# A one-layer vision tower with a two-level mixture of experts: pages of 64 rows handed out as experts need them, static block loads, LayerNorms by ln and exp, and ScalarE issuing the last stores

## The diff under test

Slots in `x_dram` come in pages of 64 rows that any expert can own. In each batch an expert gets as many new pages as its count needs beyond those it has; the pages are numbered in the order in which the batches open them. The slot of a row is its rank plus a shift of its expert, worked out on VectorE for every batch from the totals (a matmul in each batch, and a fourth matmul into the rank). `x_dram` shrinks to 13,568 rows. The whole of it is filled beforehand by four DMAs, issued by SyncE at pairs 20, 24, 28 and 32 of attention, and GpSimd waits for them before its first scatter. Each expert tile is then one static load of 128 rows; only the experts of its two pages still come from a table. Both LayerNorms take Ln and then Exp with a factor of -0.5 on ScalarE, in place of Sqrt there and a reciprocal on VectorE, and ScalarE's table is loaded at the start. In the last stage ScalarE issues the stores and SyncE only the loads.

```diff
-CAP = TILES * P
-FILL = EXPERTS * CAP
+FILLS = 4
+ROUND = float(1 << 29)
...
+            pages = x_dram.rearrange("(j p) c -> p j c", p=HALF)
+
+            def fill_pages(k):
+                n = HALVES // FILLS
+                sp.dma_start(pages[:, k * n:(k + 1) * n], fill[:, :].unsqueeze(1).to_broadcast([HALF, n, ROW])
+                             ).then_inc(S["filled"], 16)
+
             for p in range(PAIRS):
                 sp.wait_ge(S["score_mm"], p + 1)
                 if p % QUAD == QUAD - 1 and p // QUAD + 2 < GROUPS_OF_IMAGES:
                     load_bias(p // QUAD + 2)
+                if p % QUAD == QUAD - 1 and p > PAIRS // 2:
+                    fill_pages(p // QUAD - FILLS)
...
-            sp.wait_ge(S["counts_known"], 1)
-            fill_rows(sp)
...
-            sp.wait_ge(S["tiles_known"], 1)
-            sp.wait_ge(S["spare_filled"], 16)
-            sp.wait_ge(S["filled"], 16 * EXPERTS)
             for b in (len(batches) - 2, len(batches) - 1):
                 sp.wait_ge(dispatched[b % 2], 16 * sent(b))
+            sp.wait_ge(S["tiles_known"], 1)
             for j in range(EXPERT_TILES):
                 slot = j % RING
                 if j >= RING:
                     sp.wait_ge(y_scattered[slot], j // RING * 16)
-                if j % (AT_ONCE // 2) == 0:
-                    n = min(AT_ONCE, (EXPERT_TILES - j) * 2)
-                    first = numbers(sp, tile_base, j * 2, n, FILL * ROW_BYTES)
-                for x in range(2):
-                    row = first[j % (AT_ONCE // 2) * 2 + x]
-                    sp.dma_start(xg[x * HALF:(x + 1) * HALF, slot].bitcast(U8), rows_at(row)).then_inc(x_got[slot], 16)
+                sp.dma_start(xg[:, slot], x_dram[j * P:(j + 1) * P]).then_inc(x_got[slot], 16)
...
-            for i in range(TILES):
-                n = P if i < TILES - 1 else LAST
-                sp.wait_ge(S["acc_done"], i + 1)
-                sp.dma_start(rows[i * P:i * P + n], h_tok[0:n, i]).then_inc(out_stored[i % 2], 16)
-                if i + GOT < TILES:
-
-                    sp.wait_ge(S["pair_added"], i + 1)
-                    load_y(i + GOT)
-            sp.wait_ge(out_stored[0], 16 * (TILES // 2 + 1))
-            sp.wait_ge(out_stored[1], 16 * (TILES // 2))
+            for i in range(TILES - GOT):
+
+                sp.wait_ge(S["pair_added"], i + 1)
+                load_y(i + GOT)
...
+            pool.wait_ge(S["filled"], 16 * FILLS)
...
+            s.preload_act_table_set("natural_log_exp_and_others")
...
-                    s.activation(spread[:, 1 - r], bank[3][:, 0:GT], ACT.Sqrt, bias=eps[:, :]).then_inc(S["spread_done"], 1)
+                    s.activation(spread[:, 1 - r], bank[3][:, 0:GT], ACT.Ln, bias=eps[:, :]).then_inc(S["logged"], 1)
+                    act.wait_ge(S["logged"], i)
+                    s.activation(inv[:, 1 - r], spread[:, 1 - r], ACT.Exp, scale=-0.5).then_inc(S["inv_done"], 1)
...
-                        s.activation(sd2[:, (i - 1) % 2:(i - 1) % 2 + 1], moments[:, (i - 1) % 2, 1:2], ACT.Sqrt,
-                                     bias=eps[:, :]).then_inc(S["sd_done"], 1)
+                        q = slice((i - 1) % 2, (i - 1) % 2 + 1)
+                        s.activation(sd2[:, q], moments[:, (i - 1) % 2, 1:2], ACT.Ln, bias=eps[:, :]).then_inc(S["logged"], 1)
+                        act.wait_ge(S["logged"], GROUPS_OF_IMAGES + i)
+                        s.activation(rstd2[:, q], sd2[:, q], ACT.Exp, scale=-0.5).then_inc(S["rstd_done"], 1)
...
+            rows_out = out.rearrange("b s d -> (b s) d")
+            for i in range(TILES):
+                n = P if i < TILES - 1 else LAST
+                act.wait_ge(S["acc_done"], i + 1)
+                act.dma_start(rows_out[i * P:i * P + n], h_tok[0:n, i]).then_inc(out_stored[i % 2], 16)
+            act.wait_ge(out_stored[0], 16 * (TILES // 2 + 1))
+            act.wait_ge(out_stored[1], 16 * (TILES // 2))
...
+                t.matmul(bank[7][:, 0:EXPERTS], ones_b[:, :], carry[:, b % 2], start=True, stop=True).then_inc(S["totals_mm"], 1)
                 rank = bank[6][:, 0:n * EXPERTS]
                 t.matmul(rank, ones_b[:, :], seen_sum[:, :, 0:n].rearrange("p e i -> p i e"), start=True, stop=False)
                 t.matmul(rank, not_earlier[:, :], seen[:, :, 0:n].rearrange("p e i -> p i e"), start=False, stop=False)
                 t.matmul(rank, ones_b[:, :], carry[:, (b - 1) % 2].unsqueeze(1).to_broadcast([P, n, EXPERTS]),
+                         start=False, stop=False)
+                t.matmul(rank, less[:, :], limit[:, (b - 1) % 2].unsqueeze(1).to_broadcast([P, n, EXPERTS]),
...
-                    dve.wait_ge(S["spread_done"], i + 1)
-
-                    dve.wait_ge(S["xn_done"], i)
-                    v.reciprocal(inv, spread[:, 1 - r]).then_inc(S["inv_done"], 1)
                     dve.wait_ge(S["inv_done"], i + 1)
...
-                    if i0 <= i - 1:
-                        dve.wait_ge(S["sd_done"], i)
-                        v.reciprocal(rstd2[:, q:q + 1], sd2[:, q:q + 1]).then_inc(S["rstd_done"], 1)
...
-                le = lowest[:, 1, :, 0:2 * n].rearrange("p b (i a) -> p i a b", a=2)
-                lg = lowest[:, 0, :, 0:n].rearrange("p a i -> p i a")
-                pl = [place[:, c, 0:n].rearrange("p i (a b) -> p i a b", a=2) for c in range(2)]
-                link(v.tensor_scalar(pl[0], le, float(CAP), float((NG + 1) * NE * CAP), ALU.mult, ALU.add))
-                for k in range(2):
-                    last = v.scalar_tensor_tensor(out=pl[0][:, :, :, k], in0=lg, scalar=float(NE * CAP), in1=pl[0][:, :, :, k],
-                                                  op0=ALU.mult, op1=ALU.add)
-                link(last)
+
+
+                dve.wait_ge(S["totals_mm"], b + 1)
+                link(v.tensor_scalar(rounded, bank[7][:, 0:EXPERTS], HALF / 2 - 0.5, ROUND, ALU.add, ALU.add))
+                v.tensor_scalar(limit[:, b % 2], rounded, ROUND, None, ALU.subtract)
+                link(v.scalar_tensor_tensor(out=new, in0=rounded, scalar=ROUND, in1=limit[:, (b - 1) % 2],
+                                            op0=ALU.subtract, op1=ALU.subtract))
+                link(v.tensor_tensor_scan(page_end[:, b], ones_f[:, :], new,
+                                          page_end[:, b - 1, EXPERTS - 1:EXPERTS] if b else 0.0, ALU.mult, ALU.add))
+                link(v.tensor_tensor(shift, page_end[:, b], new, ALU.subtract))
+                v.scalar_tensor_tensor(out=later, in0=new, scalar=0.0, in1=page_end[:, b], op0=ALU.is_gt, op1=ALU.mult)
+                link(v.tensor_tensor(shift, shift, opened[:, (b - 1) % 2], ALU.subtract))
+                v.tensor_tensor(opened[:, b % 2], opened[:, (b - 1) % 2], later, ALU.max)
...
-                if i1 == TILES:
-                    dve.wait_ge(S["totals_mm"], 1)
-                    link(v.scalar_tensor_tensor(out=cmp[0:1, 0], in0=expert_no[0:1, :], scalar=float(CAP),
-                                                in1=bank[5][0:1, 0:EXPERTS], op0=ALU.mult, op1=ALU.add))
-                    v.tensor_scalar(fill_base, cmp[0:1, 0], float(ROW_BYTES), None, ALU.mult).then_inc(S["counts_known"], 1)
                 dve.wait_ge(S["rank_mm"], b + 1)
-                rank = bank[6][:, 0:n * EXPERTS].rearrange("p (i g e) -> p i g e", g=NG, e=NE)
+                rank = bank[6][:, 0:n * EXPERTS].rearrange("p (i e) -> p i e", e=EXPERTS)
+                sp_ = spot[:, 0:n]
+                link(v.scalar_tensor_tensor(out=sp_, in0=rank, scalar=0.0,
+                                            in1=shift.unsqueeze(1).to_broadcast([P, n, EXPERTS]), op0=ALU.is_ge, op1=ALU.mult))
+                link(v.tensor_tensor(sp_, sp_, rank, ALU.add))
+                link(v.tensor_tensor(sp_, sp_, opened[:, (b - 1) % 2].unsqueeze(1).to_broadcast([P, n, EXPERTS]), ALU.add))
+                sp_ = sp_.rearrange("p i (g e) -> p i g e", g=NG)
                 for a in range(2):
-                    link(v.tensor_tensor(pr, rank, hot1[a].unsqueeze(3).to_broadcast([P, n, NG, NE]), ALU.mult))
+                    link(v.tensor_tensor(pr, sp_, hot1[a].unsqueeze(3).to_broadcast([P, n, NG, NE]), ALU.mult))
                     link(v.tensor_reduce(ti[:, :, a], pr.rearrange("p i g e -> p i e g"), AX.X, ALU.add))
                 for k in range(2):
                     link(v.tensor_tensor(tx, ti, hot2[k], ALU.mult))
-                    link(v.tensor_reduce(pl[1][:, :, :, k], tx, AX.X, ALU.add))
-                v.tensor_tensor(pos_i[:, i0:i1], place[:, 0, 0:n], place[:, 1, 0:n], ALU.add).then_inc(S["slots_ready"], 1)
+                    last = v.tensor_reduce(place[:, 0:n].rearrange("p i (a b) -> p i a b", a=2)[:, :, :, k], tx, AX.X, ALU.add)
+                    link(last)
+                v.tensor_copy(pos_i[:, i0:i1], place[:, 0:n]).then_inc(S["slots_ready"], 1)
...
-            link(v.tensor_scalar(count_i, bank[5][:, 0:EXPERTS], float(HALF - 1), None, ALU.add))
```

(92 more changed lines are left out.)

## The program it belongs to

```python
# x: (64, 3, 96, 96); D = 128, 36 patches of 16x16 and one class token per image: 64 * 37 = 2368 tokens
h = patches @ w + b                                  # 768 -> 128
h = concat(cls_tok, h)
xn = layernorm(h)                                    # (x - mean) / sqrt(var + 1e-5)
q, k, v = xn @ Wq.T, xn @ Wk.T, xn @ Wv.T            # 8 heads of 16 for v
scores = einsum('bld,hd,bsd->bhls', q, mixing, k) + (xn @ Wb.T).T
h = h + softmax(scores / 4) @ v, heads joined, @ Wd.T + bd
xt = layernorm(h)
c1 = softmax of the 2 largest of xt @ g1 (8 groups)
c2 = softmax of the 2 largest of xt @ g2[g] (8 experts in each group)
y_ge = relu(xt @ W1[g, e] + b1[g, e]) @ W2[g, e] + b2[g, e]     # 128 -> 256 -> 128, 64 experts
h = h + sum over the 2 groups and 2 experts each of c1 * c2 * y_ge
```

## Where the time went without the edit

| | |
|---|---|
| time, median of 3 runs | 491.89 us (487.72 to 492.35) |
| the profiled execution | 494.57 us, its span 492.8 us |
| busy in the span | PE 330.2, DVE 307.8, ACT 208.9, POOL 263.6 us |
| chain that ended last | SPq 38%, PE 30%, DVE 12%, issue 7% |
| of it, line 425 (block loads) | 26% |
| of it, line 332 (fill) | 7% |
| reciprocal of the first LayerNorm, line 916, 8 times | 2.00 us each |
| a table load of ScalarE, at 18.45 and at 150.68 us | 1.28 us each |
| last stage: first load issued, last VectorE instruction | 461.38 and 483.89 us |

### Profiler output for the unedited kernel

The page is one execution under the profiler, slowest core; times in us unless marked ns, Lnnn a source line. Parts: engine busy times, 40 slices in busy tenths (PEclk is TensorE's granted clock), DMA queues, the critical chain, the costliest instruction groups (busy, mean ns, idle before and its releaser), DMA issues.

```text
span 492.8 us, 12274 instructions
## 1 busy us (share of the span) xinstructions
PE 330.2 (67%) x4129; PEld 232.7 (47%) x4129; DVE 307.8 (62%) x926; ACT 208.9 (42%) x758; POOL 263.6 (53%) x306
## 2 busy tenths in 40 slices
PE   3999789999985052260237739997979889898000
PEld 2666367777763031030014427775756667676000
DVE  0344456666654987869751128887878787786261
ACT  1344355555544152150013316665656566665000
POOL 5075774444400047477777606766566666675441
PEclk9999999999995555555555559999999999998655
DMA  8800019776600001011334352333333232321491
GB/s 321 315 5 4 3 27 371 214 214 204 188 1 0 0 24 54 32 49 49 88 96 102 89 205 62 85 88 77 80 86 77 73 83 77 81 67 30 146 306 42
DMA packets 41481, 50.72 MB, mean 103 GB/s; under 512 B 10797, under 2 KB 31186, under 8 KB 41424
## 3 DMA queue, kind: packets, MB, share of 16 engines
q1 hardware_dynamic: 35600, 40.19, 27.8%
q0 software_dynamic: 5824, 9.80, 6.2%
HBM read 36.67 MB, written 15.36 MB: 106 GB/s over the span
## 4 chain that ended last, share of the span: by engine, by line
SPq 38%; PE 30%; DVE 12%; issue 7%; DMA 4%; ACT 4%; POOL 3%; POOLq 0%; DVEq 0%; ACTq 0%
SPq L425 26%; SPq L332 7%; PE bank L720 5%; SPq L322 4%; DMA arena<-y_dram 3%; PE bank L768 3%; PE bank L820 3%; PE bank L776 3%; PE bank L790 3%; PE bank L804 3%; PE bank L798 2%; PE bank L782 1%; DVE arena L1018 1%; ACT arena L657 1%; DVE arena L1025 1%
## 5 line engine op out<-in xcount | busy, mean ns | idle before, releaser
L567 POOL DMA_INDIRECT y_dram<-arena x106 | 106.9, 1009 | 71.9 <-ACT arena L700 42.1
L690 ACT ACTIVATE arena<-bank,arena 128x64 f32<-128x64 f32 x318 | 76.8, 312 | 69.2 <-PE bank L878 67.2
L1143 DVE COPY arena<-w 128x514 f32 x212 | 88.5, 459 | 27.0 <-PE bank L890 16.2
L878 PE MATMUL bank<-arena 128*64 128x64 f32 x1696 | 74.2, 231 | 1.2 <-DVE arena L1147 1.1
L558 POOL DMA_INDIRECT x_dram<-arena x48 | 47.0, 980 | 42.7 <-DVE arena L1080 28.4
L878 PEld LDWEIGHTS bank<-arena 128*64 128x64 f32 x1696 | 59.4, 140 | 14.9 <-DVE arena L1147 2.1
L890 PE MATMUL bank<-arena 128*64 128x128 f32 x848 | 65.9, 277 | 0.3 <-ACT arena L690 0.3
L521 POOL TENSOR_TENSOR arena<-arena,wp 128x592 f32<-128x592 f32 x32 | 38.1, 1192 | 35.6 <-PE bank L782 35.5
L871 PE MATMUL bank<-ident,arena 128*128 128x128 f32 x106 | 35.4, 335 | 27.6 <-DMA arena<-x_dram 27.4
L890 PEld LDWEIGHTS bank<-arena 128*64 128x64 f32 x848 | 45.8, 140 | 0.6 <-ACT arena L690 0.6
L700 ACT ACTIVATE arena<-bank,arena 128x128 f32<-128x128 f32 x106 | 40.0, 377 | 1.3 <-PE bank L890 1.0
(11 more groups left out here) (172 smaller groups left out, 591.2 us busy)
## 6 DMA issues: line engine op xcount, KB each, us to landing
w<-w_in SPq DMA_DIRECT2D x32, 514.0 KB, 4.3
w<-patches_in SPq DMA_DIRECT2D x8, 864.0 KB, 5.3
arena<-x_dram SPq DMA_DIRECT2D x212, 32.5 KB
arena<-y_dram SPq DMA_DIRECT2D x18, 256.0 KB, 3.8
x_dram<-fill SPq DMA_DIRECT2D x65, 32.5 KB, 4.3
y_dram<-arena POOLq DMA_INDIRECT x106
out<-arena SPq DMA_DIRECT2D x18, 64.0 KB, 3.3
x_dram<-arena POOLq DMA_INDIRECT x48
```

The source lines that it names most:

```text
L567: g.indirect_dma_start(y_dram, bass.IndirectOffsetOnAxis(xg[:, slot, D:D + 1].bitcast(I32), 0), y_sb[:, slot], None, bounds_check=PICKED - ...
L690: last = s.activation(hidT[:, k % 2, half, x * HALF:(x + 1) * HALF], bank[2 + k % 2][:, col:col + HALF], ACT.Relu, bias=w_now[:, k % 3, x, ...
L878: last = t.matmul(out_[c * HALF:(c + 1) * HALF, col:col + HALF], w_now[:, k % 3, x, half * P + c * HALF:half * P + (c + 1) * HALF], xgT[:, ...
L1143: v.tensor_copy(w_now[:, j % 3, x], w[:, ds(e[x] * W_COLS, W_COLS)])
```

## Measured

Run time went down by 4.4%.

The changed kernel took 469.38 us (median of 4 runs, 469.2 to 470.85) against 491.51 us for the kernel before, measured beside it: a ratio of 0.9563, 95% interval 0.9513 to 0.9613, or 4.4% faster. The span of the profiled execution fell from 492.8 to 469.0 us. The profiled execution before (494.57 us) was longer than the four timed runs, the one after (470.85 us) the longest of its four, so the 23.8 us between their spans are a little more than the 22.1 us between the medians.

A forecast was written before the change was run, and what follows sets the result against it. The expert stage, its chain running through SyncE's two DMA issues a tile and address-table reads, was taken to decide. Terms: 492 - 21 - 3 + 6 - 5 - 3 = 466, stated as 467 us, range 459 to 477.

The forecast's parts named there:

- The prediction's largest term: Expert stage: with one static load a tile, TensorE sets the pace at 1.33 us; 146 us in place of 167, minus 21.
- start at half clock: Start of the expert stage: 5 us more, counted within the stage's predicted 146 us.
- SyncE's work would fall to about half: Expert stage: with one static load a tile, SyncE falls to about half and TensorE sets the pace.
- The fill behind the counts: Before the expert tiles: this fill disappears, but most was hidden, as GpSimd's scatters ended at the same time.
- the earlier weights: First load of the expert stage: it landed behind the late weights, which will now be there long before; minus 3 us.
- The page arithmetic: Ahead of the scatters: three VectorE passes and small ones add about 3 us a batch; two batches count, plus 6.
- The step that was mis-sized: LayerNorms: the reciprocals at the start and two table loads on the path give back about 5 us.
- The last stage: Last stage, where SyncE alternates loads and stores: gains about 3 us.
- a way to slower: Attention: fill holds back bias and weight loads, 20 us; kernel about 504 us; slower by over 1% had chance 0.02.

## Review

### Why the prediction was right, and where it missed

**The main cause.** The kernel became 4.4% faster because SyncE no longer paces the expert stage. Before, it issued two blocks of 64 rows for each of 106 tiles, 0.64 us each with the gap, and read a table of addresses every four tiles (0.52 us a read, 0.13 us a tile); 18 of the 212 issues took 0.9 to 1.9 us, which adds 0.15 us a tile. That makes 1.56 us a tile, where TensorE needed 1.31 to 1.33. One load of 128 rows is issued in 0.32 us, none took more than 0.46, and the stage fell from 168.5 to 146.3 us. With the two table-addressed loads put back alone, the kernel took 495.57 us (ratio to the kernel before 1.0069, the changed one's is 0.9563), so this part carries the whole gain. Pages, fill, LayerNorms and stores together gained nothing: 0.7% longer in the timed runs, equal in the profiled executions (492.6 and 492.8 us).

**The prediction's largest term** was 21 us for this stage, from the pace of one stretch before in which the ring still held rows loaded ahead (TensorE busy 9.66 us of 10). It measured 22.2. The 5 us that it added for a start at half clock came too: in the changed kernel the granted clock was 0.50 up to 295 us and 1.00 from 297 us on, and the stage took 146.3 us where 106 tiles at 1.33 us are 141. The mechanism was right; its account of it was coarse. It said that SyncE's work would fall to about half. It fell to about a quarter (0.32 us and a gap, of 1.56 us), for a reason that it did not have: blocks of 64 rows take 0.55 to 0.60 us to issue, a block of 128 rows 0.32 to 0.33, whether the address is static or in a register. Halving the number at the old price would have left 0.64 us a tile, also enough. Nor did the prediction have the long issues, 18 in the kernel before, each of which overlaps in time with a 16 KB packet of the DMA queue named `instruction`; whether the packets cause them was not tested. Static addresses without the larger block were not enough: with two static loads of 64 rows a tile the kernel took 481.85 us at 1.43 us a tile, of which 1.28 are the usual issues and their gaps and 0.15 the long ones, so that without the long ones it would have kept just under TensorE's 1.33. Two loads with addresses from a table cost 14 us more than two static ones (ratios of 1.0069 and 0.9786), 11 of them between the first and the last load of the expert stage. With one load of 128 rows whose address was read from a table it took 470.02 us, as fast as the static one.

The Trainium skill, page "DMA: Bandwidth & Descriptors", section "Rules for kernel authors", advises one transfer of 128 partitions in place of two to disjoint partition halves. The runs agree in the outcome: one load of 128 rows a tile gave 469.4 us, two static loads to the two halves 481.85 us. What the traces show as the price here is the issuing queue's time.

**The fill behind the counts** was said to be mostly hidden, as GpSimd's scatters ended at the same time: right. The last scatter even began 7.3 us later than before. The 3 us for the earlier weights was too small: from the last scatter to the first tile's transpose it was 10.2 us and is 4.1. The first rows land 1.74 us after their issue and not 6, and neither fills nor weights are issued between the last scatter and the first load any more.

**The page arithmetic**, three more passes of VectorE over 448 elements and a chain of small ones, was put at 3 us a batch on two batches: right. The second batch took 3.0 us more, the first 2.1 more, after a gain of 0.9 from the LayerNorm: with Sqrt and the reciprocal back alone it took 30.4 us and not 29.5.

**The step that was mis-sized is the LayerNorms** (Ln and Exp on ScalarE in place of Sqrt and a reciprocal on VectorE), put at 5 us: two table loads of 1.28 us and more than one reciprocal of 2 us at the start. They gave about 2. The sum took every such instruction off the path in full. But in the chain of the kernel with Sqrt and the reciprocals back, one table load of 1.28 us and one reciprocal of 2.02 us stand while the pipeline of groups fills; from then on each group's 5.7 us are all TensorE. What took their place is not free either: in the changed kernel an Exp of 0.45 us stands behind every Ln. With Sqrt and the reciprocals back alone the kernel took 470.99 us, 0.3% more in ratio and inside the interval, so the 2 us rest on the starts of instructions in the traces and not on the time.

**The last stage**, where the four results of each token are loaded and added and the sums stored, 3 us: 2.8 in the traces. With the stores back on SyncE alone the kernel took 472.89 us, with an interval that still touches the changed kernel's; SyncE sent a load every 0.95 us and the stage was 1.7 us longer, so 1.1 of the 2.8 us are not accounted for. The Trainium skill, page "DMA: Bandwidth & Descriptors", section "Issuing engines are not separate DMA queues", has it that a second issuing engine saves only the time of the first one's sequencer. The trace agrees: the 19 loads left SyncE within 13.7 us in place of 17.3, but each then took longer to land (4.4 us against 3.8), and their landing is the largest part of this stage's chain, 48% before and 44% after.

**What the sum left at zero** is attention: 2.3 us more. The prediction had named a way to slower with 20 us here, that the fill of 7 MB crowds the DMA engines and holds back the loads of bias and weights. The engines were crowded, but that path did not come about. Their share in the last 14 us of attention is 1.13 and was 0.01; no wait of TensorE for the bias loads grew, and the first scatter waited for VectorE's slots and not for the fill. With the fills issued before attention, attention took 88.1 us; six kernels with the fills in it took 88.4 to 90.3 us, and the kernel before 87.4. So the fills' place is the likely cause of most of the 2.3 us, but with one execution of each and a spread of 1.9 us this is not shown. A stop of TensorE by 0.8 to 1.7 us, which waits for nothing in the profile, is part of it in five of the six; how the fills would bring it about was not isolated. Attention (2.3 us) and the LayerNorms (3 us short) went against the forecast, the weights (3 us) and the tiles (1 us) went beyond it, so part of the closeness of 467 and 469.4 us is cancelling, which is luck.

### What to carry to other kernels

When a DMA queue's own issue instructions form the chain, count microseconds of issue per unit of work and compare them with the pace of the next engine, taken from a stretch where buffers were full. Make the block larger before making its address static, and read the issue time of the very shape, as the two shapes here differ by almost a factor of two. Divide the whole stretch by the number of units as well as reading the median: here every tenth issue was 1.5 to 3.5 times the median, and only these pushed two static loads a tile past TensorE. Work moved to where the DMA engines look idle also takes the issuing queue's time: the four fills moved ahead of attention made the kernel 20 us slower (489.8 us), as SyncE took 37 us to issue three of the fills and the first of the small stores that attention needs. Look at what that queue must send next.

### What the runs showed of the hardware that was not expected

- On SyncE the issue of a DMA of 64 rows of 520 bytes took 0.55 us (address in a register) or 0.60 us (static), of 128 such rows 0.33 and 0.32 us. The 64-row fills of the kernel before, which go the other way, took 0.55 us as well. Why fewer rows take longer was not found.
- With 64-row loads one issue in ten took 0.8 to 1.9 us, and all 55 of these in three kernels overlap in time with a 16 KB packet of the DMA queue named `instruction`; with 128-row loads the same 20 packets came and no issue took more than 0.46 us.
- Fills of 1.7 MB in 520-byte rows, issued one behind the other, held SyncE for 7.6 to 10 us each, and the small store behind them for 9.3 us, while the first fill, with no fill ahead of it, was issued in 0.66 us: the price falls on the DMA that follows.
- TensorE stopped for 0.8 to 1.7 us in the midst of matmuls that waited for nothing, in five of six kernels with the DMA engines full at that point. The sixth is the one in which the `instruction` packet before that step started earliest.
